# Causal attention: row tiles of a head in the order 512, 128, 384, 256 columns, and covered waits left out

**Profiler page.** The page is one execution under the profiler, slowest core; times in us unless marked ns, Lnnn a source line. Parts: engine busy times, 40 slices in busy tenths (PEclk is TensorE's granted clock), DMA queues, the critical chain, the costliest instruction groups (busy, mean ns, idle before and its releaser), DMA issues. The chain is left out here.

```text
span 3012.4 us, 56738 instructions
## 1 busy us (share of the span) xinstructions
PE 2933.8 (97%) x20474; PEld 2213.0 (73%) x20474; DVE 2286.2 (76%) x5291; ACT 2123.3 (70%) x4002; POOL 559.2 (19%) x575
## 2 busy tenths in 40 slices
PE   7999999989999999999999999999999999999998
PEld 6887788866666787777777777777777777777765
DVE  6444444189989555888888888888888888888756
ACT  2211211099999312999999999999999999999875
POOL 1220121033322000212112121212121121212022
PEclk9999999999999999999999999999999999999999
DMA  5343444278777596312212122213121121212051
GB/s 186 113 147 115 136 131 132 77 188 195 188 181 174 171 276 203 71 36 57 49 44 62 36 71 67 71 36 71 36 60 47 45 62 36 71 36 60 23 149 78
DMA packets 304756, 300.22 MB, mean 100 GB/s; under 512 B 16160, under 2 KB 233440, under 8 KB 304224
## 3 DMA queue, kind: packets, MB, share of 16 engines
q1 hardware_dynamic: 304480, 296.59, 36.6%
HBM read 204.25 MB, written 92.27 MB: 98 GB/s over the span
## 5 line engine op out<-in xcount | busy, mean ns | idle before, releaser
L1300 PE MATMUL d_T<-feed_ident,d_prob 128*128 128x128 f32 x6144 | 838.3, 273 | 1.4 <-ACT d_PT L1404 0.8
L1393 ACT ACTIVATE d_prob<-d_prob,dsmall_nmax 128x1608 f32<-128x1608 f32 x512 | 836.1, 1633 | 0.6 <-DVE dsmall_nmax L1460 0.6
L1300 PEld LDWEIGHTS d_T<-feed_ident,d_prob 128*128 128x128 f32 x6144 | 732.8, 141 | 57.3 <-issue 11.9
L1404 ACT ACTIVATE d_PT<-d_T 128x512 f32<-128x512 f32 x1024 | 596.1, 594 | 149.7 <-PE d_T L1300 148.7
L1460 DVE CUSTOM_DVE_ANT_0 d_prob<-d_SC,cross_mask 128x804 f32<-128x804 f32 x512 | 508.8, 994 | 173.4 <-PE d_SC L1283 173.4
L1460 DVE CUSTOM_DVE_ANT_0 d_prob<-d_SC,cross_mask,dsmall_nmax 128x804 f32<-128x804 f32 x512 | 535.6, 1046 | 0.1
L1322 PE MATMUL ffn_O<-d_PT,near_V 128*32 128x512 f32 x3072 | 408.7, 604 | 0.0
L773 ACT ACTIVATE b_prob<-b_prob,b_nmax 128x128 f32<-128x128 f32 (+3 forms) x512 | 284.6, 563 | 99.5 <-DVE b_nmax L818 96.6
L1471 DVE COPY d_PT<-d_T 128x512 f32<-128x512 f32 x512 | 351.1, 686 | 4.7 <-PE d_T L1300 4.7
L1283 PE MATMUL d_SC<-cross_K,feed_Q 128*128 128x402 f32 x1024 | 320.3, 394 | 4.3 <-DVE dsmall_nmax L1460 3.9
L1283 PE MATMUL d_SC<-cross_K,qs_Q 128*128 128x402 f32 x1024 | 319.7, 393 | 0.0
(11 more groups left out here) (200 smaller groups left out, 4251.7 us busy)
## 6 DMA issues: line engine op xcount, KB each, us to landing
cross_kraw<-in_ctxT SPq DMA_DIRECT2D x128, 201.0 KB, 3.7
a_wraw<-in_wqkvT SPq DMA_DIRECT2D x48, 512.0 KB, 6.0
qk_hi<-a_st_hi SPq DMA_DIRECT2D x64, 256.0 KB, 2.4
qk_lo<-a_st_lo SPq DMA_DIRECT2D x64, 256.0 KB, 2.3
a_x<-in_x SPq DMA_DIRECT2D x16, 512.0 KB, 4.4
v_dram<-a_vst SPq DMA_DIRECT2D x32, 256.0 KB, 2.3
feed_K<-qk_hi SPq DMA_DIRECT2D x32, 256.0 KB, 7.0
feed_K<-qk_lo SPq DMA_DIRECT2D x32, 256.0 KB, 7.0
```

Source lines behind the costliest of these rows:

```text
L1300: last = nc.tensor.transpose(T[:, b, c * P:(c + 1) * P], prob[:, n % RING, (4 * g + c) * P:(4 * g + c + 1) * P], ident[:, :])
L1393: nc.scalar.activation(prob[:, n % RING, :], prob[:, n % RING, :], ACT.Exp, bias=nmax[:, s, 1, n:n + 1], scale=-1.0, accum_out=rsum[:, s, ...
L1404: nc.scalar.activation(PT[:, qt % 2, 4 * g:4 * g + 4, j * P:(j + 1) * P], T[:, slot_of(use), :].rearrange("p (c t) -> p c t", t=P), ACT.Co ...
```

**Starting point.**

| what | before |
|---|---|
| median of 3 runs | 3014.3 us (3013.75 to 3016.99) |
| profiled execution, its own time | 3014.33 us |
| its span | 3012.4 us |
| TensorE matmul busy | 2933.8 us, 97% |
| VectorE busy | 2286.2 us, 76% |
| ScalarE busy | 2123.3 us, 70% |
| granted TensorE clock, mean | 0.996 |
| transposes of stage b (L712) | 604.9 to 999.4 us |

**Reference program.**

```python
B, T, C = x.shape                      # 4, 512, 1024
n_head = 32; h = C // n_head           # 32
q, k, v = (proj(wq), proj(wk), proj(wv))
q = _apply_rope(q, sin, cos); k = _apply_rope(k, sin, cos)
scores = jnp.einsum('bnth,bnsh->bnts', q, k) * (1.0 / math.sqrt(h))
scores = jnp.where(causal, scores, -jnp.inf)
attn = jax.nn.softmax(scores, axis=-1)
out = jnp.einsum('bnts,bnsh->bnth', attn, v)
...
x = x + _L0_attn_ref(_layernorm(x), wq, wk, wv, wo)                 # causal, above
x = x + _L0_xattn_ref(_layernorm(x), ctx, ctx, 0, mask)             # 512 x 1601 keys
x = x + _L0_ffn_ref(_layernorm(x), ...)
```

**Change tried.** In stage b the four tiles of a head are taken in the order 512, 128, 384, 256 columns. Each engine still copies the widths that it copied before: ScalarE those of 128 and 384 columns, VectorE those of 256 and 512. Waits that another wait or an engine's own order covers are left out, in stage b and in the cross attention, stage d (the classes of waits there: the exponent ahead of the first transposes, two of three ahead of a value product, the reuse of the `prob` ring ahead of the maxima).

```diff
+    WIDTH_AT = [3, 0, 2, 1]
-    ON_ACT = [n for n in range(NB) if n % 2 == 0]
+    ON_ACT = [n for n in range(NB) if WIDTH_AT[n % QT] % 2 == 0]
-    def evac_done(eng, count):
-
-        it, n = count
-        wait(eng, ev_act, it * len(ON_ACT) + sum(m < n for m in ON_ACT))
-        wait(eng, ev_dve, it * (NB - len(ON_ACT)) + sum(m < n for m in range(NB) if m not in ON_ACT))
+    def evac_done(eng, it, n):
+
+        sem = ev_act if n in ON_ACT else ev_dve
+        wait(eng, sem, it * NB // 2 + sum(m <= n and (m in ON_ACT) == (n in ON_ACT) for m in range(NB)))
...
         def scores(it, n, s):
-            j, qt = n // QT, n % QT
+            j, qt = n // QT, WIDTH_AT[n % QT]
...
         def transposes(it, n, s):
-            pe.wait_ge(ex_done, it * NB + n + 1)
-
             i, m = before(it, n, T_BANK)
-            evac_done(pe, (i, m + 1))
-            for c in range(n % QT + 1):
+
+            if n not in ON_ACT or i < 0:
+                pe.wait_ge(ex_done, it * NB + n + 1)
+            evac_done(pe, i, m)
+            for c in range(WIDTH_AT[n % QT] + 1):
...
                 pe.wait_ge(v_in[s], (turn(it, s) + 1) * 16)
-                evac_done(pe, (it + 1, 0))
-
-                wait(pe, ao_ready, it)
+                evac_done(pe, it, NB - 2)
+
+                evac_done(pe, it, NB - 1)
...
         def exponent(it, n, s):
             act.wait_ge(mx_done, it * NB + n + 1)
-            row = prob[:, n % RING, 0:(n % QT + 1) * P]
+            m = n // QT * QT + WIDTH_AT[n % QT]
+            row = prob[:, n % RING, 0:(WIDTH_AT[n % QT] + 1) * P]
             nc.scalar.activation(row, row, ACT.Exp,
                                  bias=nmax[:, s, n:n + 1], scale=-1.0,
-                                 accum_out=rsum[:, s, n:n + 1]).then_inc(ex_done, 1)
+                                 accum_out=rsum[:, s, m:m + 1]).then_inc(ex_done, 1)
...
         def maxima(it, n, s):
-            qt = n % QT
+            qt = WIDTH_AT[n % QT]
...
-            wait(dve, tr_done, it * NB + n - RING + 1)
...
         def scale(it, s):
-            dve.wait_ge(osb_ready, it + 1)
             dve.wait_ge(rb_ready, it + 1)
...
@@ stage d @@
-            if g == 0:
-                pe.wait_ge(ex_done, it * NB + n + 1)
+            if g == 0 and it * NB + n == 0:
+                pe.wait_ge(ex_done, 1)
...
             if r == 0:
-                for use in (("full", qt, R - 1, 2), ("last", qt)):
-                    e, c = count(use, it)
-                    wait(pe, ev[e], c)
-
-                wait(pe, osb_ready, it * QT + qt)
+                e, c = count(("last", qt), it)
+                pe.wait_ge(ev[e], c)
...
             if half == 0:
-
-                unit, j = n // R, n % R
-                u = ("last", unit - 2) if unit >= 2 else ("last", unit + 2)
-                i = it if unit >= 2 else it - 1
-                wait(dve, tr_done, filled(u, i))
                 start = 3e38
```

More of the change, by code:

```diff
@@ L771, in exponent @@
             act.wait_ge(mx_done, it * NB + n + 1)
-            row = prob[:, n % RING, 0:(n % QT + 1) * P]
+            m = n // QT * QT + WIDTH_AT[n % QT]
+            row = prob[:, n % RING, 0:(WIDTH_AT[n % QT] + 1) * P]
             nc.scalar.activation(row, row, ACT.Exp,
                                  bias=nmax[:, s, n:n + 1], scale=-1.0,
-                                 accum_out=rsum[:, s, n:n + 1]).then_inc(ex_done, 1)
+                                 accum_out=rsum[:, s, m:m + 1]).then_inc(ex_done, 1)
         def evac(it, n, s):
-            j, qt = n // QT, n % QT
-            if n == ON_ACT[0]:
-                wait(act, pv_done, it - 1)
+            j, qt = n // QT, WIDTH_AT[n % QT]
             act.wait_ge(tr_done, it * NB + n + 1)
@@ L822, in evac @@
         def evac(it, n, s):
-            j, qt = n // QT, n % QT
-            if n == 0:
-                wait(dve, pv_done, it - 1)
+            j, qt = n // QT, WIDTH_AT[n % QT]
             dve.wait_ge(tr_done, it * NB + n + 1)
```

**Outcome.** The kernel now needs 1.6% more time.

The change made the kernel slower: 3064.97 us median (3063.66 to 3066.38, 6 runs) against 3015.64 us (3013.27 to 3017.99, 6 runs) of the kernel before in the same job. The ratio is 1.0163, with a 95% interval of 1.0152 to 1.0174. The prediction had the direction, and its range ended at 3055 us.

A forecast was written before the change was run, and what follows sets the result against it. The prediction took a loop through all engines of the causal stage as the bound; its terms gave about +1.0 us an iteration, +32 us, with 24 taken as likeliest: 3038 us, range 3000 to 3055.

The forecast's parts named there:

- The stage is a loop through the engines, not one full engine: Causal stage, 32 iterations of 12.34 us: no engine saturated for its own sake; gaps come from a loop through all.
- The wide copy caught behind the first value products: Causal stage, VectorE: next maxima stand behind the 512-column copy; loop 4.0 us, idle about 1.5 instead of 0.86, 0.65 more.
- a short gap of a narrow copy that goes: Causal stage: a short gap of 0.2 us an iteration before the old narrow copy disappears.
- The second value products: Causal stage: the second, shorter value products cost about 0.5 us more an iteration by the same loop.
- the head with the spreading and the scale: Causal stage: the scale behind the spread costs 0.2 us more an iteration.
- gaps that might close into one another: Causal stage: some gaps may close into one another, so 24 us is taken as likeliest from the sum of +32.
- The waits left out are free: Cross stage: omitted waits lie on TensorE, busy 1399.5 of 1400 us; satisfied waits hide behind queued matmuls, so 0.
- The strongest way to the other side: Causal stage: unseen slack and alternating wide and narrow TensorE work let ScalarE close half its 22 us idle: 3002 us.

**Why the prediction had the direction and missed the size.**

The prediction put 3038 us, 3000 to 3055, and the kernel took 3064.97. The cause, stated outright: the time went into VectorE's in-order list of the causal stage. In the new order its copy of a 512-column tile is the first thing that needs TensorE's work from behind the value products, and the next maxima stand behind that copy. VectorE stood idle at copies for 69.9 us of the stage, where it had stood for 5.8 us at copies and 26.7 us at maxima. The stage became 46.3 us longer and the kernel 49 us slower. With the order kept and only the wide copies moved behind one more maxima, the kernel took 3011.24 us against 3015.26 us for the kernel before, and the idle time at copies was 4.1 us. Below, a head is four units, timed from one 128-column maxima to the next.

- **The stage is a loop through the engines, not one full engine: right.** The prediction read from busy times of 92.3, 92.0 and 95.3 in 100 us that no engine sets the pace alone. After the change all of them fell to about 85 with the same work. The Trainium skill, "Perfetto Trace Analysis", section "Optimization Strategy", advises to find the gaps of the engine and the semaphore behind them; here this had to be done for VectorE, although ScalarE was the fullest by occupancy.

- **The wide copy caught behind the first value products: right, and sized well as a loop.** The prediction put 4.0 us from one small maxima to the next and 1.5 us of idle time. The trace shows 4.11 us and 1.37 us. Against the old order the head has 0.42 us more (3.69 before), where the prediction had 0.65 less 0.2 for a short gap of a narrow copy that goes.

- **The second value products: right.** The prediction said about 0.5 us more; the copy there is stopped for 0.52 us, and before there was no stop of its kind. Together, with the value products cut to one of 128 columns in both orders (one execution each), the orders were 20.7 us apart in the stage in place of 46.3: the products carry 25.6 us, 0.80 us an iteration. The prediction's terms for them add up to 0.95 (0.65 + 0.5 - 0.2).

- **The term that failed: the head with the spreading and the scale, taken as 0.2 us an iteration.** That head took 3.80 us against 3.33 (medians of 28 iterations), 0.47 more, and without the value products it is the same: 3.80 against 3.32. Two other heads took 0.10 and 0.11 us more without the value products, which the prediction put at nothing. Over the whole stage the new order costs 20.7 us without the value products, 0.65 us an iteration. The main part was overlooked. The score of unit 15 uses the bank of unit 13 and waits for maxima that now stand behind the wide copy of unit 8: TensorE waits 0.70 us there, its spreading comes late, and VectorE's copy of unit 11 is stopped for 0.35 us. With the banks in strict turn this stop was gone, the head took 3.42 us in place of 3.80, and the stage was 11.1 us shorter, at 3052.15 us for the kernel. The remaining 9.6 us of the 20.7 were not isolated by a run of their own. Without the value products the old order keeps ScalarE busy for 318.3 of 320 us, the new one for 306.7; which small wait takes the rest stays open. With the wide copies moved none of the loss was left, which points to the place of the wide copy here too.

- **The sum was taken too low as well.** The terms (0.65, 0.5 and 0.2 more, 0.2 less) add up to 1.15 us an iteration, 37 us; they were written as about 1.0, 32 us, and then 8 were taken off as gaps that might close into one another. They did not close: the stops of 1.37, 0.52 and 0.35 us come again in the next iteration as 1.36, 0.51 and 0.35. The terms as they were would have given 3051 us, 14 us short. Of these the part that stays without the value products makes 14.4 (0.65 less 0.2, times 32), and the value products, taken 0.15 us too high, take 4.8 off again. Of the rest 3.0 lie outside the stage and 1.3 in the time that the forecast started from (3014.3 against 3015.64).

- **The waits left out are free: right.** With the old order put back and the waits still left out the kernel took 3018.64 us against 3015.26, ratio 1.0006 (0.9997 to 1.0016). The cross stage took 1673.5 us before and 1673.9 after. The prediction said that the waits there lie on TensorE; one of them, on the reuse of the `prob` ring, is in VectorE's list, and it made no difference that can be seen.

- **The strongest way to the other side did not occur.** It let ScalarE close half of its 22 us of idle time, as TensorE's wide and narrow steps alternate (half of 22 off 3014 is 3003; the prediction wrote 3002). ScalarE had that chance only as long as the maxima arrive, and it waited 66.5 us for them. Once the wide copies stood behind the small maxima, the new order was faster than the kernel before by 0.15% (0.9985, 0.9975 to 0.9994), so the order of widths and the place of the copy belong together. That this came the way the prediction meant is not shown: ScalarE was busy for 301.9 of 320 us there and for 302.8 before.

- **A test of the mechanism from the other side.** With the value products moved one unit later, behind the wide transposes, the kernel took 3031.77 us: the copy ran during the products and the stop, now at the maxima, was 0.75 us. That leaves 16 us of loss (3015.85 for the kernel before, beside it).

**What to carry to other kernels.**

Before reordering units in a pipeline over several in-order engines, write down, for each place where one engine stops feeding (here TensorE's value products), the first instruction of every other list that needs work from behind it, and what stands behind that instruction. An instruction that nobody waits for soon, such as a wide copy, should not stand ahead of one that releases the loop, such as the row maxima; here a lag longer by one unit gave back the 49 us that the order had cost, and 4 more. Look for the one slot of a buffer ring that is reused sooner than the others, since a reordering can put a stopped instruction in front of it (here the wide copy, 11 us of the stage). And when the terms of such a loop repeat in every iteration, take their sum without a discount.

**What the hardware showed beside this.**

The granted clock at the start of stage e, where TensorE is busy for 16 to 17 us in 20, differed between the profiled executions. In the profiled execution before, it stayed at 1.00, which is the 2.4 GHz level, in the stretch from 2865 to 2885. In the one after it was 0.89 in the same place, a mix with the 1.2 GHz level, and 0.94 in the next 20 us, though stage e is the same in both. In the 20 us ahead of these TensorE was busy for 19.0 us before and for 18.7 after. The two executions, first the kernel before; columns: stretch, its length, busy us (and instructions) of TensorE, weight loads, VectorE, ScalarE and GpSimd, granted clock, DMA share, GB/s:

```profile
2845.00:2865.00 20.00, 18.99 (x167) 12.52 (x165) 9.67 (x29) 13.17 (x24) 2.39 (x4) 1.00 0.33 100
2865.00:2885.00 20.00, 16.17 (x68) 10.45 (x69) 8.32 (x24) 15.64 (x29) 1.23 (x5) 1.00 1.12 260
```

```profile
2892.00:2912.00 20.00, 18.65 (x164) 12.18 (x162) 9.33 (x27) 13.17 (x25) 2.39 (x4) 1.00 0.34 102
2912.00:2932.00 20.00, 17.02 (x64) 10.60 (x65) 7.97 (x23) 14.30 (x27) 1.31 (x5) 0.89 1.14 269
2932.00:2952.00 20.00, 19.81 (x83) 13.48 (x82) 11.83 (x38) 14.21 (x32) 4.46 (x20) 0.94 0.57 153
```

From its first to its last wide product the stage took 131.7 us before and 134.4 after. These 2.7 us are part of the 49.3 us between the two spans. They are not put down to the change of order: the kernel with the old order put back (0.85 and 0.90 in those stretches) has the lower clock too, and so have the ones with the wide copies moved (0.88 and 0.95) and with the value products one unit later (0.85 and 0.98); the one with the score banks in strict turn (1.00) has not. One execution of each was profiled, so what decides it stays open.
